# Empty rows of the last tile found from the masks during the last chunk, in a graph attention layer

## The chip, the cores and the metric

One NeuronCore of a Trainium2 chip runs the whole program. The metric is the device time of one execution in microseconds (us); a lower time is better. The engines are TensorE (PE; its weight loads are shown apart, as PEld), VectorE (DVE), ScalarE (ACT), GpSimd (POOL) and SyncE (SP), which issues DMAs.

## The reference

A graph attention layer on 4096 nodes with 128 features, a residual and a layer norm:

```python
h = x @ W                                   # [4096, 128]
s1, s2 = h @ a[:128, 0], h @ a[128:, 0]
e = leaky_relu(s1[:, None] + s2[None, :], 0.2)
att = softmax(where(adj > 0, e, -1e12), axis=1)   # adj: int32, about 1 in 256 is set
y = x + elu(att @ h)
out = (y - mean(y)) / sqrt(var(y) + 1e-5)   # over the 128 features
```

A row of `adj` without any edge gets the same weight for every node, so that its `att @ h` is the mean of `h`.

## The kernel before

The 4096 output rows are worked in 4 **chunks** of 1024 rows, each of 8 **tiles** of 128 rows. A chunk is a sum over 4096 columns in 32 **steps** `k` of 128 columns. In step `k` ScalarE has turned the int32 adjacency into a bf16 mask (`mask_ring`, L529, two steps in one instruction), VectorE makes the weights with one instruction over 128x1024 values (`weigh`, L716: the larger of a row factor `r` and a column factor `q`, cut by the mask to zero where there is no edge), and TensorE multiplies them by `y` for each of the 8 tiles (`add_up`, L1032). `y` has 129 columns: the last one gives the sum of weights of a row. A float32 product of 128x129 shows in the trace as two matmul records with a weight load each.

The weights go into `p_ring`, which has 8 places. So `weigh` of step `k` waits until TensorE has done step `k - 8` (`p_used`). The last 4 steps of the last chunk write into `xT`, which is free by then, and wait for no place. Between its steps of the last chunk VectorE also finishes the chunk before: `totals` behind step 7, `residual` behind step 15, `row_moments` behind step 16, and `normalise` behind step 19, which waits for `rstd` of GpSimd. GpSimd makes `h_new` (L415) from what `totals` wrote.

TensorE takes steps 0 to 19 of the last chunk for all 8 tiles and the last 12 steps (20 to 31) by **groups** of tiles: group 0 is tiles 0 to 2, and groups 1 to 5 are one tile each (tiles 3 to 7). Group 0 waits for the weights of each step; behind its last step all weights are there. The sums lie in PSUM in `last_sums_of(...)`. Groups 3 and 4 write into banks that were read before, and wait for ScalarE's reading (`last_exp_ready`).

Behind the sums of group `g`, in this order on VectorE: `last_totals(g)` writes `floored` (the sum of weights, at least the smallest float), `scale` (its reciprocal) and `empty` (1 where the sum was zero); `last_rows(g)` writes `num = lonely * empty + x` (L935; `lonely` is what a row without an edge adds), `part_sum = min(exp_h, 1) + num` (L941) and `resid = open_h * scale + part_sum` (L947); `last_moments(g)` takes mean and variance (L955, L959). ScalarE gives `open_h` (relu of the sums, L639) when `floored` is there and `exp_h` (L644) when `scale` is there. GpSimd makes `rstd` (L452), ScalarE or, for the last tile, VectorE the result, and SP stores it. Each engine works its instructions strictly in the written order; VectorE goes from `last_moments(g)` to `last_totals(g + 1)`.

Of the kernel before, what the change touches and what calls it, by code (L numbers as in the profile page):

```python
# [84 lines left out]
def gat_layer(nc, x_rows, x_head, x_next, x_c1, x_c2, x_c3, packed, identity, adj, out, r_dram):  # L85
    with ExitStack() as ctx:
# [3 lines left out]
        def sem(name):  # L90
            return ctx.enter_context(nc.semaphore(name))
# [63 lines left out]
        lonely = sb("lonely", [P, P])  # L155
        minus_mean = sb("minus_mean", [P, TILES])
        shift = sb("shift", [P, TILES])

        ps = ctx.enter_context(nc.psum_tensor("ps", [P, 8 * BANK], F32))

# [57 lines left out]
        r_turned_ps = ps[0:STEPS, BANK:BANK + P]  # L218
        hsum_ps = ps[:, 4 * BANK:4 * BANK + P]
        warm_ps = ps[:, 0:WARM]  # L220


        w_landed = sem("w_landed")
# [93 lines left out]
        minus_mean_ready = sem("minus_mean_ready")  # L317
        last_rstd_ready = sem("last_rstd_ready")
        shift_ready = sem("shift_ready")

        block = ctx.enter_context(nc.Block())

# [336 lines left out]
        def _(dve):  # L659
            nc.vector.memset(warm[:], 0.0).then_inc(warm_set, 1)  # L660
            nc.vector.memset(power[:], -0.5)
            nc.vector.memset(ones_sq[:], 1.0)
            nc.vector.memset(eps_col[:], EPS).then_inc(consts_set, 1)

            dve.wait_ge(wa_summed, 1)
# [98 lines left out]
            def early_share():  # L764
# [8 lines left out]
                dve.wait_ge(logs_ready, 3)  # L773
                nc.vector.scalar_tensor_tensor(log_share[:], late_log[:], LOG_CUT, early_log[:], ALU.min, ALU.subtract).then_inc(logs_ready, 1)

            def totals(c, g, before, tiles):

                a = acc(c)
                t = slice(tiles[0], tiles[-1] + 1)
                if c == 0:  # L780
                    dve.wait_ge(early_saved, 1)
                    nc.vector.tensor_tensor(early_sums[:, :, 0:YW], early_sums[:, :, 0:YW], a[:, :, 0:YW], ALU.add).then_inc(early_joined, 1)
                    dve.wait_ge(early_joined, 1)
                    a = early_sums
                nc.vector.tensor_scalar(empty[:, t], a[:, t, P], 0.0, None, ALU.is_equal).then_inc(empty_found, 1)
                dve.wait_ge(empty_found, g + 1)
                nc.vector.scalar_tensor_tensor(total[:, t], empty[:, t], float(N), a[:, t, P], ALU.mult, ALU.add
                                               ).then_inc(total_done, 1)
                dve.wait_ge(hsum_copied, 1)
                if before:  # L790
                    dve.wait_ge(h_new_ready, before)
                for n in tiles:
                    if n == tiles[1]:
                        dve.wait_ge(total_done, g + 1)
                        nc.vector.reciprocal(scale[:, t], total[:, t]).then_inc(scale_ready, 1)
                    u = nc.vector.scalar_tensor_tensor(num[:, n * P:(n + 1) * P], h_sum[:], empty[:, n:n + 1], a[:, n, 0:P],
                                                       ALU.mult, ALU.add)
                u.then_inc(num_ready, 1)
# [62 lines left out]
            for c in range(1, CHUNKS):  # L861
                rows = r[:, c * ROWS:(c + 1) * ROWS]
                dve.wait_ge(r_landed[c - 1], 16)
                for k in range(PAIR * BODY):
                    step = c * STEPS + k
                    if step % PAIR == 0:
                        dve.wait_ge(mask_ready, step // PAIR + 1)
                    dve.wait_ge(p_used, step - P_RING + 1)
                    weigh(rows, k, q[:, k:k + 1])
                    if k == TOTALS_AT:  # L870
                        dve.wait_ge(p_used, c * STEPS)
                        totals(c - 1, c - 1, c - 1, range(TILES))

                def turn_of_steps(turn, between):
                    for k in range(PAIR * BODY):
                        if k % PAIR == 0:
                            dve.wait_ge(mask_ready, turn * BODY + (c * UNITS + k // PAIR + 1))
                        dve.wait_ge(p_used, turn * (PAIR * BODY) + (c * STEPS + k - P_RING + 1))
                        at = turn * (PAIR * BODY) + k
                        weigh(rows, k, q[:, at:at + 1])  # L880
                        if between:
                            between(k)
# [20 lines left out]
            for k in range(STEPS - PAIR * BODY, STEPS):  # L903
                if k % PAIR == 0:
                    dve.wait_ge(mask_ready, c * UNITS + k // PAIR + 1)
                if k < STEPS - LATE:
                    dve.wait_ge(p_used, c * STEPS + k - P_RING + 1)
                weigh(r[:, c * ROWS:(c + 1) * ROWS], k, q[:, k:k + 1], p_of(c, k))
# [10 lines left out]
            def last_totals(g):  # L919
# [5 lines left out]
                nc.vector.tensor_scalar(floored[:, t], last_sums_of(TAIL[g])[:, :, P], TINY, None, ALU.max).then_inc(floor_ready, 1)  # L925
                dve.wait_ge(floor_ready, g + 1)
                nc.vector.reciprocal(scale[:, t], floored[:, t]).then_inc(last_scale_ready, 1)
                nc.vector.tensor_scalar(empty[:, t], floored[:, t], TINY, None, ALU.is_equal).then_inc(last_empty_found, 1)

            def last_rows(g):  # L930

# [28 lines left out]
                u.then_inc(last_moments_ready, 1)  # L960

            for g in range(GROUPS):
                last_totals(g)
                last_rows(g)
                last_moments(g)
            n = TILES - 1
            dve.wait_ge(last_moments_ready, GROUPS)
# [7 lines left out]
        def _(pe):  # L975
# [123 lines left out]
            for g in range(GROUPS):  # L1099
                if LAST_HOME[TAIL[g][0]] == (5, 1):  # L1100
                    pe.wait_ge(last_exp_ready, 2)
                if LAST_HOME[TAIL[g][0]] == (6, 1):
                    pe.wait_ge(last_exp_ready, 3)
                for k in range(STEPS - GROUPED, STEPS):
                    if g == 0:
                        pe.wait_ge(p_ready, c * STEPS + k + 1)
# [27 lines left out]
```

## Time and profile before

| | us |
|---|---|
| median of 3 runs | 252.66 |
| lowest, highest | 252.03, 253.12 |
| the profiled execution, its own time | 252.63 |
| its span, first to last instruction | 250.8 |
| TensorE busy in the span | 244.0 |
| VectorE busy | 218.1 |
| ScalarE busy | 148.8 |
| GpSimd busy | 60.2 |

The profiled execution took 1.8 us more than its span, and 0.03 us less than the median. A record of an instruction can overlap the next one on its engine by some 0.08 us, so what an instruction costs in a row of its like is the distance of two starts, not its length.

### The profile page before, as it was taken

The page shows a single profiled execution, that of the slowest core. Times are in us where ns is not written, and L with a number is a line of the kernel's source. Part 1 is how long each engine was busy: PE and PEld are TensorE (multiplying, and loading weights), DVE is VectorE, ACT ScalarE, POOL GpSimd, SP SyncE. Part 2 cuts the span into 40 slices and gives each one's busy share as a digit, 9 for nine tenths or more (in the row PEclk, how much of TensorE's full clock was granted, in tenths as well). Part 3 has the DMA queues.
Part 4 walks back from the last instruction along what each step waited for, and adds up shares of the span by engine and source line. Part 5 has one row for each costly group of instructions (what it writes and reads, how often), then busy time and mean ns, then how long its engine had stood idle before and what let it go on. Part 6 is the DMA issues. An engine that isn't in the chain of part 4 may idle for free.

```text
span 250.8 us, 5487 instructions
## 1 busy us (share of the span) xinstructions
PE 244.0 (97%) x2142; PEld 241.0 (96%) x2142; DVE 218.1 (87%) x345; ACT 148.8 (59%) x138; POOL 60.2 (24%) x55
## 2 busy tenths in 40 slices
PE   8999999999999999999999999999999999999991
PEld 6899999999999999999999999999999999999991
DVE  1399989999999999997779999996769999997874
ACT  4599989896773096567453844484563753530352
POOL 0003024798004925100005005000003005100252
PEclk9999999999999999999999999999999999999997
DMA  7999999999999479999998696879988495200011
GB/s 216 392 421 359 423 397 365 395 405 426 422 418 423 175 286 371 394 428 429 421 352 307 231 400 248 330 267 417 359 316 304 161 412 189 84 3 0 1 54 33
DMA packets 12723, 75.46 MB, mean 301 GB/s; under 512 B 1424, under 2 KB 2464, under 8 KB 4640
## 3 DMA queue, kind: packets, MB, share of 16 engines
q1 hardware_dynamic: 11088, 69.67, 70.9%
q0 software_dynamic: 1472, 5.26, 5.4%
q10 hardware_dynamic: 144, 0.26, 0.4%
q8 instruction: 13, 0.21, 0.3%
q14 instruction: 6, 0.05, 0.1%
HBM read 73.07 MB, written 2.11 MB: 300 GB/s over the span
## 4 chain that ended last, share of the span: by engine, by line
PE 90%; DVE 3%; ACT 2%; POOL 2%; issue 2%; POOLq 0%; DVEq 0%
PE ps L1032 86%; PE ps L989 2%; PE ps L979 1%; POOL rstd L452 1%; PE ps L1000 1%; DVE resid L947 1%; ACT exp_h L644 1%; DVE stats L955 1%; DVE part_sum L941 0%; ACT early_r L504 0%; ACT res L653 0%; POOL minus_mean L448 0%; DVE p_ring L721 0%; DVE moments L959 0%; POOL var_eps L447 0%
## 5 line engine op out<-in xcount | busy, mean ns | idle before, releaser
L1032 PE MATMUL ps<-y,p_ring 128*128 128x129 f32 (+1 forms) x1984 | 223.9, 275 | 0.3 <-DVE p_ring L721 0.3
L1032 PEld LDWEIGHTS ps<-y,p_ring 128*128 128x128 f32 x1984 | 222.6, 192 | 0.8 <-issue 0.4
L716 DVE SCALAR_TENSOR_TENSOR p_ring<-r,q,mask_ring 128x1024 f32<-128x1024 f32 x108 | 141.3, 1356 | 12.7 <-PE ps L1032 12.6
L529 ACT ACTIVATE mask_ring<-adj_ring 128x2048 bf16<-128x2048 int32 x62 | 117.9, 1909 | 55.6 <-DVE p_ring L716 48.1
L415 POOL TENSOR_TENSOR h_new<-num,scale 128x1024 f32<-128x1024 f32 x3 | 14.4, 4796 | 81.7 <-issue 64.5
L370 POOL TENSOR_TENSOR y<-y 128x512 f32<-128x512 f32 x5 | 8.8, 1779 | 31.1 <-ACT y L516 20.7
L716 DVE SCALAR_TENSOR_TENSOR p_ring<-early_r,early_q,mask_ring 128x1024 f32<-128x1024 f32 x12 | 16.3, 1395 | 0.0
L542 ACT ACTIVATE exp_h<-h_new 128x1024 f32<-128x1024 f32 x3 | 3.2, 1058 | 16.8 <-POOL h_new L415 16.8
L639 ACT ACTIVATE open_h<-ps 128x128 f32<-128x128 f32 (+1 forms) x6 | 1.8, 305 | 13.7 <-DVE floored L925 13.7
L424 POOL TENSOR_SCALAR var_eps<-moments 128x8 f32<-128x8 f32 x3 | 3.5, 1156 | 22.8 <-DVE moments L818 22.8
L989 PEld LDWEIGHTS ps<-weights,xT 128*128 128x128 f32 x64 | 7.9, 198 | 0.8 <-DVE y L683 0.5
L824 DVE TENSOR_SCALAR res<-resid,moments,rstd 128x128 f32<-128x128 f32 x25 | 6.8, 342 | 1.8 <-POOL rstd L428 1.1
L989 PE MATMUL ps<-weights,xT 128*128 128x130 f32 x64 | 8.3, 283 | 0.0
L1032 PE MATMUL ps<-y,xT 128*128 128x129 f32 x64 | 8.1, 275 | 0.0
L428 POOL TENSOR_TENSOR rstd<-var_eps,power 128x8 f32<-128x8 f32 x3 | 7.7, 2550 | 0.2
L1032 PEld LDWEIGHTS ps<-y,xT 128*128 128x128 f32 x64 | 7.6, 192 | 0.0
L402 POOL TENSOR_SCALAR y<-y,drop 128x1032 f32<-128x1032 f32 x2 | 6.9, 3464 | 0.0
L447 POOL TENSOR_SCALAR var_eps<-moments 128x1 f32<-128x1 f32 (+1 forms) x5 | 1.2, 231 | 21.9 <-DVE moments L959 21.7
L721 DVE SCALAR_TENSOR_TENSOR p_ring<-early_r,early_q,mask_ring 128x512 f32<-128x512 f32 (+1 forms) x9 | 5.9, 690 | 0.3
L653 ACT ACTIVATE res<-resid,shift,rstd 128x128 f32<-128x128 f32 x7 | 3.2, 489 | 4.1 <-POOL shift L456 4.1
L475 ACT ACTIVATE x_copy<-xT 128x1024 f32<-128x1024 f32 x4 | 4.2, 1054 | 1.9 <-DMA xT<-x_next 1.9
L814 DVE BATCH_NORM_STATS2 stats<-resid 128x6 f32<-128x128 f32 x24 | 4.9, 277 | 0.0
(110 smaller groups left out, 102.8 us busy)
## 6 DMA issues: line engine op xcount, KB each, us to landing
adj_ring<-adj SPq DMA_DIRECT2D x63, 1024.0 KB, 7.6
x_sb<-x_rows POOLq DMA_DIRECT2D x4, 512.0 KB, 7.5
xT<-x_c SPq DMA_DIRECT2D x3, 512.0 KB, 5.9
r<-r_dram POOLq DMA_DIRECT2D x3, 512.0 KB, 4.3
out<-res POOLq DMA_DIRECT2D x3, 512.0 KB, 6.3
adj_ring<-adj SPq DMA_DIRECT2D x2, 512.0 KB, 7.7
out<-res SPq DMA_DIRECT2D x5, 64.0 KB, 1.6
xT<-x_head ACTq DMA_DIRECT2D x1, 256.0 KB, 3.2
```

The source lines that it names most:

```text
L370: nc.gpsimd.tensor_tensor(y3[:, t, 0:P], y3[:, t, 0:P], f[:, t].unsqueeze(2).broadcast_to([P, Y_GROUP, P]), ALU.mult).then_inc(y_spread, 1)
L402: nc.gpsimd.tensor_scalar(y3[:, t, 0:YW], y3[:, t, 0:YW], drop[:], None, ALU.mult).then_inc(y_dropped, 1)
L415: nc.gpsimd.tensor_tensor(rows_of(h_new, tiles).rearrange("p (n c) -> p n c", c=P), rows_of(num, tiles).rearrange("p (n c) -> p n c", c=P) ...
L428: nc.gpsimd.tensor_tensor(rstd[:, t], var_eps[:, t], power[:, t], ALU.pow).then_inc(rstd_ready, 1)
L475: nc.scalar.activation(x_copy[:], xT[:, c * ROWS:(c + 1) * ROWS], ACT.Identity, accum_out=x_part[:, c:c + 1]).then_inc(xsum_done, 1)
L529: nc.scalar.activation(mask_ring[:, s], adj_ring[:, s], ACT.Relu, scale=OPEN).then_inc(mask_ready, 1)
L716: nc.vector.scalar_tensor_tensor(p_tile, rows, q_col, m, ALU.max, ALU.min).then_inc(p_ready, 1)
L721: return nc.vector.scalar_tensor_tensor(p_ring[:, k, cols], early_r[:, cols], early_q[:, k:k + 1], m, ALU.max, ALU.min)
L814: u = nc.vector.bn_stats(stats[:, n], resid[:, n * P:(n + 1) * P])
L824: u = nc.vector.tensor_scalar(res[:, c % 2, cols], resid[:, cols], moments[:, n, 0:1], rstd[:, n:n + 1], ALU.subtract, ALU.mult)
L989: return nc.tensor.matmul(h_home(t), xT[:, t * P:(t + 1) * P], w_ext, start=True, stop=True)
L1032: m = nc.tensor.matmul(sums_of(c, k, n)[:, 0:YW], p_of(c, k)[:, n * P:(n + 1) * P], y_tile, start=(first and slot == 0), stop=True, skip_g ...
```

## The change

A new tile `any_edge` (128x128, bf16) holds, for the 128 rows of the last tile (tile 7), the largest mask that was seen so far: `see_edges(k)` joins the mask of step `k` to it. It is called in each of the 32 steps of the last chunk, ahead of `weigh`: a copy for step 0 and a `max` of two bf16 tiles for the other 31. One more matmul of TensorE, ahead of group 3, multiplies `any_edge` by a column of ones into one column of PSUM bank 0 (`edges_ps`), which gives a row's sum over its 128 partitions: zero where the row has no edge. VectorE takes `empty` for tile 7 from it and computes `num` for that tile before it turns to the last sums (`lonely_rows_of_last_tile`). `last_totals(5)` no longer writes `empty`, and `final_rows` joins the other way round: first `part_sum = open_h * scale + num`, then `resid = min(exp_h, 1) + part_sum`. Groups 0 to 4 stay as they were.

```diff
@@ -155,6 +155,8 @@
         lonely = sb("lonely", [P, P])
         minus_mean = sb("minus_mean", [P, TILES])
         shift = sb("shift", [P, TILES])
+        any_edge = sb("any_edge", [P, P], BF16)
+        ones_short = sb("ones_short", [P, 1], BF16)
         ps = ctx.enter_context(nc.psum_tensor("ps", [P, 8 * BANK], F32))
@@ -218,6 +220,7 @@
         r_turned_ps = ps[0:STEPS, BANK:BANK + P]
         hsum_ps = ps[:, 4 * BANK:4 * BANK + P]
         warm_ps = ps[:, 0:WARM]
+        edges_ps = ps[:, 0 * BANK + BANK - 1:0 * BANK + BANK]
         w_landed = sem("w_landed")
@@ -317,6 +320,9 @@
         minus_mean_ready = sem("minus_mean_ready")
         last_rstd_ready = sem("last_rstd_ready")
         shift_ready = sem("shift_ready")
+        edges_seen = sem("edges_seen")
+        edges_counted = sem("edges_counted")
+        last_relu_ready = sem("last_relu_ready")
         block = ctx.enter_context(nc.Block())
@@ -660,6 +666,7 @@
             nc.vector.memset(warm[:], 0.0).then_inc(warm_set, 1)
             nc.vector.memset(power[:], -0.5)
             nc.vector.memset(ones_sq[:], 1.0)
+            nc.vector.memset(ones_short[:], 1.0)
             nc.vector.memset(eps_col[:], EPS).then_inc(consts_set, 1)
             dve.wait_ge(wa_summed, 1)
@@ -772,6 +779,15 @@
                 nc.vector.tensor_scalar(early_log[:], early_log[:], LOG_CUT, None, ALU.min).then_inc(logs_ready, 1)
                 dve.wait_ge(logs_ready, 3)
                 nc.vector.scalar_tensor_tensor(log_share[:], late_log[:], LOG_CUT, early_log[:], ALU.min, ALU.subtract).then_inc(logs_ready, 1)
+            def see_edges(k):
+                m = mask_ring[:, (k // PAIR) % MASK_RING, k % PAIR, (TILES - 1) * P:]
+                if k == 0:
+                    nc.vector.tensor_copy(any_edge[:], m).then_inc(edges_seen, 1)
+                else:
+                    dve.wait_ge(edges_seen, k)
+                    nc.vector.tensor_tensor(any_edge[:], any_edge[:], m, ALU.max).then_inc(edges_seen, 1)
             def totals(c, g, before, tiles):
@@ -865,6 +881,8 @@
                     step = c * STEPS + k
                     if step % PAIR == 0:
                         dve.wait_ge(mask_ready, step // PAIR + 1)
+                    if c == CHUNKS - 1:
+                        see_edges(k)
                     dve.wait_ge(p_used, step - P_RING + 1)
                     weigh(rows, k, q[:, k:k + 1])
                     if k == TOTALS_AT:
@@ -877,6 +895,8 @@
                             dve.wait_ge(mask_ready, turn * BODY + (c * UNITS + k // PAIR + 1))
                         dve.wait_ge(p_used, turn * (PAIR * BODY) + (c * STEPS + k - P_RING + 1))
                         at = turn * (PAIR * BODY) + k
+                        if c == CHUNKS - 1:
+                            see_edges(at)
                         weigh(rows, k, q[:, at:at + 1])
                         if between:
                             between(k)
@@ -903,6 +923,7 @@
             for k in range(STEPS - PAIR * BODY, STEPS):
                 if k % PAIR == 0:
                     dve.wait_ge(mask_ready, c * UNITS + k // PAIR + 1)
+                see_edges(k)
                 if k < STEPS - LATE:
                     dve.wait_ge(p_used, c * STEPS + k - P_RING + 1)
                 weigh(r[:, c * ROWS:(c + 1) * ROWS], k, q[:, k:k + 1], p_of(c, k))
@@ -925,7 +946,32 @@
                 nc.vector.tensor_scalar(floored[:, t], last_sums_of(TAIL[g])[:, :, P], TINY, None, ALU.max).then_inc(floor_ready, 1)
                 dve.wait_ge(floor_ready, g + 1)
                 nc.vector.reciprocal(scale[:, t], floored[:, t]).then_inc(last_scale_ready, 1)
-                nc.vector.tensor_scalar(empty[:, t], floored[:, t], TINY, None, ALU.is_equal).then_inc(last_empty_found, 1)
+                if g < GROUPS - 1:
+                    nc.vector.tensor_scalar(empty[:, t], floored[:, t], TINY, None, ALU.is_equal).then_inc(last_empty_found, 1)
+            def lonely_rows_of_last_tile():
+                n = TILES - 1
+                cols = slice(n * P, ROWS)
+                dve.wait_ge(edges_counted, 1)
+                nc.vector.tensor_scalar(empty[:, n:], edges_ps, 0.0, None, ALU.is_equal).then_inc(last_empty_found, 1)
+                dve.wait_ge(last_empty_found, GROUPS)
+                nc.vector.scalar_tensor_tensor(num[:, cols], lonely[:], empty[:, n:], x_sb[:, c % 2, cols], ALU.mult, ALU.add
+                                               ).then_inc(last_x_ready, 1)
+            def final_rows():
+                g, n = GROUPS - 1, TILES - 1
+                cols = slice(n * P, ROWS)
+                dve.wait_ge(last_x_ready, GROUPS)
+                dve.wait_ge(last_open_ready, GROUPS)
+                dve.wait_ge(last_scale_ready, GROUPS)
+                nc.vector.scalar_tensor_tensor(part_sum[:, cols], open_h[:, cols], scale[:, n:], num[:, cols], ALU.mult, ALU.add
+                                               ).then_inc(last_relu_ready, 1)
+                dve.wait_ge(last_relu_ready, 1)
+                dve.wait_ge(last_exp_ready, g + 1)
+                nc.vector.scalar_tensor_tensor(resid[:, cols], exp_h[:, cols], 1.0, part_sum[:, cols], ALU.min, ALU.add
+                                               ).then_inc(last_resid_ready, 1)
             def last_rows(g):
@@ -960,8 +1006,13 @@
                 u.then_inc(last_moments_ready, 1)
             for g in range(GROUPS):
+                if g == GROUPS - 1:
+                    lonely_rows_of_last_tile()
                 last_totals(g)
-                last_rows(g)
+                if g < GROUPS - 1:
+                    last_rows(g)
+                else:
+                    final_rows()
                 last_moments(g)
             n = TILES - 1
             dve.wait_ge(last_moments_ready, GROUPS)
@@ -1101,6 +1152,10 @@
                     pe.wait_ge(last_exp_ready, 2)
                 if LAST_HOME[TAIL[g][0]] == (6, 1):
                     pe.wait_ge(last_exp_ready, 3)
+                if g == 3:
+                    pe.wait_ge(consts_set, 1)
+                    pe.wait_ge(edges_seen, STEPS)
+                    nc.tensor.matmul(edges_ps, any_edge[:], ones_short[:], start=True, stop=True).then_inc(edges_counted, 1)
                 for k in range(STEPS - GROUPED, STEPS):
                     if g == 0:
                         pe.wait_ge(p_ready, c * STEPS + k + 1)
```

**VectorE, steps 27 to 31 of the last chunk.** In the program before, one row is one step (`L716` is `weigh`), and `mean_part` follows:

```order
L716 SCALAR_TENSOR_TENSOR p_ring<-r,q,mask_ring 128x1024 [waits p_used]
L716 SCALAR_TENSOR_TENSOR xT<-r,q,mask_ring 128x1024 [waits mask_ready]
L716 SCALAR_TENSOR_TENSOR xT<-r,q,mask_ring 128x1024
L716 SCALAR_TENSOR_TENSOR xT<-r,q,mask_ring 128x1024 [waits mask_ready]
L716 SCALAR_TENSOR_TENSOR xT<-r,q,mask_ring 128x1024
L911 TENSOR_SCALAR mean_part<-h_sum 128x128 [waits mean_exp_ready]
```

In the changed program (`L790` is the `max` of `see_edges`, `L723` is `weigh`):

```order
L790 TENSOR_TENSOR any_edge<-any_edge,mask_ring 128x128 [waits edges_seen]
L723 SCALAR_TENSOR_TENSOR p_ring<-r,q,mask_ring 128x1024 [waits p_used]
L790 TENSOR_TENSOR any_edge<-any_edge,mask_ring 128x128 [waits edges_seen,mask_ready]
L723 SCALAR_TENSOR_TENSOR xT<-r,q,mask_ring 128x1024
L790 TENSOR_TENSOR any_edge<-any_edge,mask_ring 128x128 [waits edges_seen]
L723 SCALAR_TENSOR_TENSOR xT<-r,q,mask_ring 128x1024
L790 TENSOR_TENSOR any_edge<-any_edge,mask_ring 128x128 [waits edges_seen,mask_ready]
L723 SCALAR_TENSOR_TENSOR xT<-r,q,mask_ring 128x1024
L790 TENSOR_TENSOR any_edge<-any_edge,mask_ring 128x128 [waits edges_seen]
L723 SCALAR_TENSOR_TENSOR xT<-r,q,mask_ring 128x1024
L932 TENSOR_SCALAR mean_part<-h_sum 128x128 [waits mean_exp_ready]
```

Each step has a second instruction, ahead of its `weigh`. In steps 8 to 23 the wait on `p_used` stands on that new instruction; in steps 0 to 7 and 24 to 31 it stays on `weigh`.

**VectorE, from the last instruction of group 4 to the moments of group 5.** Before:

```order
L959 BN_AGGR moments<-stats 128x2 [waits last_stats_ready]
L925 TENSOR_SCALAR floored<-ps 128x1 [waits last_sums]
L927 RECIPROCAL scale<-floored 128x1 [waits floor_ready]
L928 TENSOR_SCALAR empty<-floored 128x1
L935 SCALAR_TENSOR_TENSOR num<-lonely,empty,x_sb 128x128 [waits last_empty_found]
L941 SCALAR_TENSOR_TENSOR part_sum<-exp_h,num 128x128 [waits last_x_ready,last_exp_ready]
L947 SCALAR_TENSOR_TENSOR resid<-open_h,scale,part_sum 128x128 [waits last_open_ready,last_part_ready]
L955 BN_STATS stats<-resid 128x6 [waits last_resid_ready]
L959 BN_AGGR moments<-stats 128x2 [waits last_stats_ready]
```

Changed (`L957` and `L959` are `lonely_rows_of_last_tile`, `L969` and `L973` are `final_rows`):

```order
L1005 BN_AGGR moments<-stats 128x2 [waits last_stats_ready]
L957 TENSOR_SCALAR empty<-ps 128x1 [waits edges_counted]
L959 SCALAR_TENSOR_TENSOR num<-lonely,empty,x_sb 128x128 [waits last_empty_found]
L946 TENSOR_SCALAR floored<-ps 128x1 [waits last_sums]
L948 RECIPROCAL scale<-floored 128x1 [waits floor_ready]
L969 SCALAR_TENSOR_TENSOR part_sum<-open_h,scale,num 128x128 [waits last_scale_ready,last_open_ready,last_x_ready]
L973 SCALAR_TENSOR_TENSOR resid<-exp_h,part_sum 128x128 [waits last_exp_ready,last_relu_ready]
L1001 BN_STATS stats<-resid 128x6 [waits last_resid_ready]
L1005 BN_AGGR moments<-stats 128x2 [waits last_stats_ready]
```

`empty` and `num` have moved ahead of the wait on `last_sums`. Between `scale` and the statistics there were four instructions, and now there are two.

**TensorE, groups 2 and 3.** Before:

```order
L1032 MATMUL ps<-y,p_ring 128x129 x8
L1032 MATMUL ps<-y,xT 128x129 x4
L1032 MATMUL ps<-y,p_ring 128x129 [waits last_exp_ready]
L1032 MATMUL ps<-y,p_ring 128x129 x7
L1032 MATMUL ps<-y,xT 128x129 x4
```

Changed (`L1158` is the new matmul of one column):

```order
L1083 MATMUL ps<-y,p_ring 128x129 x8
L1083 MATMUL ps<-y,xT 128x129 x4
L1158 MATMUL ps<-ones_short,any_edge 128x1 [waits edges_seen,consts_set,last_exp_ready]
L1083 MATMUL ps<-y,p_ring 128x129 x8
L1083 MATMUL ps<-y,xT 128x129 x4
L1083 MATMUL ps<-y,p_ring 128x129 [waits last_exp_ready]
```

The wait on `last_exp_ready` now stands on the new matmul, together with one on `edges_seen`.

## Rows read from the trace of the kernel before

**Rows 1.** The page: TensorE's busy time, and its granted clock in 40 slices.

```profile
PE 244.0 (97%) x2142; PEld 241.0 (96%) x2142; DVE 218.1 (87%) x345; ACT 148.8 (59%) x138; POOL 60.2 (24%) x55
...
PEclk9999999999999999999999999999999999999997
```

**Rows 2.** The page: the chain that ended last, by engine.

```profile
PE 90%; DVE 3%; ACT 2%; POOL 2%; issue 2%; POOLq 0%; DVEq 0%
```

**Rows 3.** Timeline of VectorE, last chunk: start, length, engine, line, operation.

```profile
188.00 1.29 DVE L716 SCALAR_TENSOR_TENSOR p_ring<-r,q,mask_ring 128x1024 f32<-128x1024 f32 x1 [0.43 <-PE ps L1032]
...
191.62 10.24 DVE L716 SCALAR_TENSOR_TENSOR p_ring<-r,q,mask_ring 128x1024 f32<-128x1024 f32 x7
202.30 1.28 DVE L716 SCALAR_TENSOR_TENSOR p_ring<-r,q,mask_ring 128x1024 f32<-128x1024 f32 x1 [0.43 <-PE ps L1032]
...
209.32 3.64 DVE L716 SCALAR_TENSOR_TENSOR p_ring<-r,q,mask_ring 128x1024 f32<-128x1024 f32 x3
213.34 2.14 DVE L824 TENSOR_SCALAR res<-resid,moments,rstd 128x128 f32<-128x128 f32 x8 [0.37 <-POOL rstd L428]
215.40 9.65 DVE L716 SCALAR_TENSOR_TENSOR p_ring<-r,q,mask_ring 128x1024 f32<-128x1024 f32 x8
224.97 4.86 DVE L716 SCALAR_TENSOR_TENSOR xT<-r,q,mask_ring 128x1024 f32<-128x1024 f32 x4
229.75 0.22 DVE L911 TENSOR_SCALAR mean_part<-h_sum 128x128 f32<-128x128 f32 x1
229.88 0.22 DVE L912 TENSOR_SCALAR mean_exp<-mean_exp 128x128 f32<-128x128 f32 x1
230.20 0.29 DVE L915 TENSOR_TENSOR lonely<-mean_part,mean_exp 128x128 f32<-128x128 f32 x1
```

**Rows 4.** The same timeline, three of the seven steps from 191.62 on.

```profile
192.81 2.92 DVE L716 SCALAR_TENSOR_TENSOR p_ring<-r,q,mask_ring 128x1024 f32<-128x1024 f32 x1
...
199.24 1.27 DVE L716 SCALAR_TENSOR_TENSOR p_ring<-r,q,mask_ring 128x1024 f32<-128x1024 f32 x1
200.58 1.28 DVE L716 SCALAR_TENSOR_TENSOR p_ring<-r,q,mask_ring 128x1024 f32<-128x1024 f32 x1
```

**Rows 5.** Timelines of TensorE's weight loads, and of its matmuls.

```profile
228.78 2.76 PEld L1032 LDWEIGHTS ps<-y,xT 128*128 128x128 f32 x24
231.47 0.64 PEld L1032 LDWEIGHTS ps<-y,p_ring 128*128 128x128 f32 x5
...
238.72 1.06 PE L1032 MATMUL ps<-y,xT 128*128 128x129 f32 x8
239.72 2.05 PE L1032 MATMUL ps<-y,p_ring 128*128 128x129 f32 x16
```

**Rows 6.** Timeline of GpSimd in the last chunk, the product for h_new.

```profile
191.85 2.81 POOL L415 TENSOR_TENSOR h_new<-num,scale 128x1024 f32<-128x1024 f32 x1 [32.60 <-issue]
```

**Rows 7.** Timeline of all engines, the last tile's stages.

```profile
244.92 0.18 DVE L959 BATCH_NORM_AGGREGATE moments<-stats 128x2 f32<-128x6 f32 x1
...
245.38 0.16 DVE L925 TENSOR_SCALAR floored<-ps 128x1 f32<-128x1 f32 x1 [0.28 <-PE ps L1032]
...
245.57 0.28 ACT L639 ACTIVATE open_h<-ps 128x128 f32<-128x128 f32 x1 [0.44 <-DVE floored L925]
245.57 0.16 DVE L927 RECIPROCAL scale<-floored 128x1 f32<-128x1 f32 x1
245.66 0.14 DVE L928 TENSOR_SCALAR empty<-floored 128x1 f32<-128x1 f32 x1
...
245.77 0.37 ACT L644 ACTIVATE exp_h<-ps,scale 128x128 f32<-128x128 f32 x1
245.83 0.35 DVE L935 SCALAR_TENSOR_TENSOR num<-lonely,empty,x_sb 128x128 f32<-128x128 f32 x1
246.29 0.29 DVE L941 SCALAR_TENSOR_TENSOR part_sum<-exp_h,num 128x128 f32<-128x128 f32 x1
...
246.62 0.35 DVE L947 SCALAR_TENSOR_TENSOR resid<-open_h,scale,part_sum 128x128 f32<-128x128 f32 x1
```

## The prediction

> **What bounds the kernel now.** I read the page first: TensorE is busy for 97% of the span [rows 1], and the chain that ended last lies on TensorE for 90% of it, with a short tail on VectorE, ScalarE and GpSimd [rows 2]. So an edit matters if it makes TensorE wait, or if it changes what follows its last matmul. The change does both: it adds work on VectorE in the last chunk and shortens the last tile's stages. Hence I read two timelines closely, VectorE's over the last chunk and that of all engines over the last tile.
>
> VectorE over the last chunk [rows 3, 4]. Up to 189 us it waits for TensorE before each `weigh` (0.43 us at 188.00). From then on it is different: it must also do `totals`, `residual`, `row_moments` and `normalise` of the chunk before, and from 191.62 to 230 it has almost no idle time. One `weigh` costs 1.196 us there: eight take 9.65, so (9.65 - 1.28) / 7. TensorE's records are 0.112 us apart (24 weight loads from 228.78 to 231.47 [rows 5]), so it takes 1.79 us for a full step of 16 records but only 0.67 us for one of group 0 with its 6. In its last twelve steps it eats what VectorE has stored up, and its margin is smallest at the end. Of its 24 weight loads of steps 28 to 31 the 19th, the first of step 31, starts at 228.78 + 18 x 0.112 = 230.80. The weights of step 31 are written at 224.97 + 4.86 = 229.83 [rows 3]. The margin is 0.97 us; I take off 0.07 for the signal, a choice, and keep 0.90.
>
> **What is added in the chunk.** 32 small instructions on VectorE, one for each step, each followed by `weigh` on the same queue; what is queued behind them is every later `weigh`, and TensorE waits for those. Those of steps 0 to 7 fall into idle gaps like that of 0.43 us and cost nothing. The 24 of steps 8 to 31 don't.
>
> The price of one: the trace has no bf16 `max` of two tiles. Nearest are three rows of 128x128 float32 [rows 3]: a one-input instruction costs 0.13 us (229.75 to 229.88), recorded as 0.22, so a record is 0.09 longer than the cost; the two-input L915 is recorded as 0.29, so it costs about 0.21. The new one has two inputs, of half the bytes each, so it reads as many bytes as the first. I choose 0.15 us, near the first with a little for the second input, and keep 0.13 and 0.21 as bounds. The extreme low end is 0.09, the distance of two instructions of one column (245.57 to 245.66) [rows 7], as if 128 columns cost no more than one.
>
> The two float32 inputs at 0.21 us are the bound that speaks against the change. The Trainium skill ("VectorE: DVE Perf Modes", the perf-mode tier table) says that `tensor_tensor` runs at twice the rate on bf16 in SBUF and only at the single rate on float32. By it half of the 128 elements' time would fall away: an estimate of 0.14 us instead of 0.21, and a total of 253.7 instead of 255.3; no row here shows a bf16 pair.
>
> What absorbs it, with the price p of one:
> - Step 14 begins 1.34 us behind step 13, 0.14 more than a `weigh` costs, and step 15 begins 1.72 behind step 14, 0.52 more [rows 3, 4]; both wait for TensorE's freeing of a place. That takes up 0.66.
> - `normalise` begins at 213.34, while the three `weigh` ahead of it were through by about 209.32 + 3 x 1.18 = 212.86: it waits 0.48 for GpSimd's `rstd`, which is counted from the moments. The three new instructions in between fill it: 3p, at most 0.48.
> - The margin of step 31: 0.90.
>
> With p = 0.15: 24 x 0.15 = 3.60, less 0.66, less 0.45, less 0.90 leaves TensorE waiting 1.59 us in all, at steps 29 to 31 of group 0. Earlier steps are safe: step 20's weights are there at 215.40 + 1.28 = 216.68, and TensorE comes to it 11 x 0.67 before 230.80, at 223.4. All later groups follow group 0 directly, so the end moves by 1.59. ScalarE's masks don't become late: it is busy for 59% of the span [rows 1] and waits for VectorE's own progress.
>
> **The matmul.** One more on TensorE, ahead of group 3. A float32 record of 129 columns costs 0.112 us; this has one column and one load, so I take at most 0.11. It costs nothing at the end: group 3's last matmul starts at 238.72 + 7 x 0.112 = 239.50, group 4 could start at 239.61 and starts at 239.72 [rows 5], since it waits for ScalarE's reading of a bank. That gap covers 0.11. What it waits for (`edges_seen`) is long done. If the cover is gone it costs 0.11.
>
> **The last tile [rows 7].** Now, on VectorE: `floored` 245.38, `scale` 245.57, `empty` 245.66, `num` 245.83, `part_sum` 246.29, `resid` 246.62 to 246.97. Changed, with the same distances:
> - group 4's moments at 244.92 are followed by `empty` 0.10 later (245.02), `num` 0.17 later (245.19; `empty` to `num` is 245.66 to 245.83) and `floored` 0.26 later (a 128x128 instruction of 0.35 less 0.09), at 245.45. The sums were there for 245.38, so the moved pair costs 0.07 of VectorE's idle 0.28 and more.
> - `scale` and ScalarE's `open_h` at +0.19: 245.64; `open_h` ends 245.92, `exp_h` runs from 245.84 to 246.21.
> - `part_sum` starts 0.04 behind `open_h`, at 245.96, takes 0.35, to 246.31; by then `exp_h` is done. `resid` starts 246.34 and, now of the form of L941, takes 0.29, to 246.63, where it was 246.97.
>
> The gain is 0.34 us; bounds 0.20 (each hand-over 0.05 slower) and 0.41 (`floored` not delayed). Behind it nothing changes: statistics, moments, `rstd`, result and store follow one another.
>
> **Sum.** + 1.59 - 0.34 = + 1.25 us on the profiled execution's 252.63, which is the median of the runs but for 0.03: **253.9 us**.
>
> **Rivals.**
> 1. The `max` costs 0.21 like the float32 pair. 24 x 0.21 = 5.04, less 0.66, 0.48 and 0.90 is 3.00, less 0.34 is + 2.66: 255.3. For it: L915 is the only two-input `TENSOR_TENSOR` of this size. Against: the bytes.
> 2. The other side, not slower: the new instruction hides in the issue of its neighbours. At p = 0.09 it is 2.16 - 0.66 - 0.27 - 0.90 = 0.33, which the last tile gives back: 252.6. That is the point from which it decides (21p = 0.66 + 0.90 + 0.34); below p = 0.074 TensorE never waits and the whole 0.34 stays: 252.3. For it: VectorE's records overlap. Against: even a one-input instruction of this size costs 0.13.
> 3. GpSimd's product. It starts at 191.85 and takes 2.81 us [rows 6], and in it one `weigh` takes 2.92 instead of 1.28 [rows 4]: a stall of 1.64. With more two-input instructions there, VectorE could be held twice: + 1.64, so 255.5. It could also win and lose no time at all, but then step 15 waits for TensorE all the same and starts only 0.15 late, not 8 x 0.15 - 0.66 = 0.54, so it saves 0.4: 253.5. The Trainium skill ("GPSIMD Engine Reference", Key points) says that GpSimd shares its SBUF interfaces with VectorE and contends with instructions of two SBUF inputs; the trace agrees (2.92 against 1.28).
> 4. TensorE's clock. It is granted at the full level until the matmuls end, and falls only in the last slice [rows 1]. TensorE has not been idle within the stretch so far. If its waits at steps 29 to 31 made it fall to the lower of its two levels, the following groups (2.7 us each) would take twice that while it lasts: one group more is 256.6. The waits are 1.6 us in three pieces, so I hold it unlikely.
> 5. The change does not do what it says at the end since ScalarE's `exp_h` comes last and not `part_sum`. Then `resid` would wait for it as `part_sum` did, the gain would fall to 0.1, and the time be 254.1. By the above it ends at 246.21, before `part_sum`'s 246.31, so I give it no chance of its own: it lies in the forecast's span.
>
> **Chances and range.** This kernel's measurement tells a change of about 0.5% (1.26 us) from none. Forecast with p of 0.12 to 0.18, + 0.6 to + 1.9 us: 0.52, half of it above 1.26. Rival 1: 0.20. Rival 2 and what lies between it and the forecast: 0.16. Rivals 3 and 4: 0.08. Faster by more than 1.26, which nothing above can give: 0.04. So slower 0.26 + 0.20 + 0.08 = 0.54, same 0.26 + 0.16 = 0.42, faster 0.04. The range 252.4 to 255.7 reaches nearly to rival 2's 252.3 and takes in rival 1; the likeliest case's own is 253.2 to 254.6.
>
> **What would show it.** In the new trace: 31 `max` records of about 0.24 us with `weigh` starting 0.15 behind each; `weigh` of step 31 ending at about 232.3 instead of 229.83; TensorE idle about 1.6 us in two or three pieces between 229 and 233, for VectorE; the first `floored` near 233.5 instead of 231.94; `resid` of the last tile ending 1.18 us behind the start of `floored` instead of 1.59. I am wrong if TensorE doesn't wait there, if the price of `max` in a row is outside 0.13 to 0.21, or if the last tile's stages take as long as before.

## The result and the profile after

| | before | changed |
|---|---|---|
| median of 11 runs, us | 252.32 | 253.76 |
| lowest to highest | 251.84 to 253.12 | 253.27 to 254.61 |
| profiled execution: span | 250.8 | 251.8 |
| VectorE busy in it | 218.1 | 222.2 |

The ratio is 1.0058 (95% interval 1.0046 to 1.0070): slower by 1.2 to 1.8 us. Step 7's `weigh` starts 0.39 us earlier in the changed kernel's execution (187.61 us) than in that of before (188.00, [rows 3]), by chance of the start; so I compare times counted from there. In the kernel before, the first `floored` is this row, 43.94 us behind that start:

```profile
231.94 0.16 DVE L925 TENSOR_SCALAR floored<-ps 128x3 f32<-128x3 f32 x1 [1.45 <-PE ps L1032]
```

Timeline of VectorE in the changed kernel, last chunk (columns as in [rows 3]; L790 is the `max` of `see_edges`, L723 `weigh`, L840 the result of the chunk before, L946 `floored`):

```profile
187.03 0.22 DVE L790 TENSOR_TENSOR any_edge<-any_edge,mask_ring 128x128 bf16<-128x128 bf16 x1
187.61 1.28 DVE L723 SCALAR_TENSOR_TENSOR p_ring<-r,q,mask_ring 128x1024 f32<-128x1024 f32 x1 [0.36 <-PE ps L1083]
...
192.69 2.92 DVE L723 SCALAR_TENSOR_TENSOR p_ring<-r,q,mask_ring 128x1024 f32<-128x1024 f32 x1
...
202.19 0.21 DVE L790 TENSOR_TENSOR any_edge<-any_edge,mask_ring 128x128 bf16<-128x128 bf16 x1
202.33 1.27 DVE L723 SCALAR_TENSOR_TENSOR p_ring<-r,q,mask_ring 128x1024 f32<-128x1024 f32 x1
...
208.92 0.64 DVE L834 BATCH_NORM_AGGREGATE moments<-stats 128x2 f32<-128x6 f32 x8
...
213.90 2.14 DVE L840 TENSOR_SCALAR res<-resid,moments,rstd 128x128 f32<-128x128 f32 x8 [0.37 <-POOL rstd L434]
...
230.60 0.22 DVE L790 TENSOR_TENSOR any_edge<-any_edge,mask_ring 128x128 bf16<-128x128 bf16 x1
230.74 1.28 DVE L723 SCALAR_TENSOR_TENSOR xT<-r,q,mask_ring 128x1024 f32<-128x1024 f32 x1
...
233.21 0.16 DVE L946 TENSOR_SCALAR floored<-ps 128x3 f32<-128x3 f32 x1 [0.53 <-PE ps L1083]
```

A `max` lies 0.13 to 0.14 us ahead of its `weigh` (202.19 to 202.33, 230.60 to 230.74). Before 189 us it lies in VectorE's wait for TensorE. Later, step 15 has no idle time left ahead of it, where it had 0.43. The result of the chunk before still waits for GpSimd, by the same 0.37 as in [rows 3]. The weights of step 31 end at 232.02, 2.19 us later than in [rows 3], or 2.58 counted from step 7.

TensorE's weight loads of the last four steps of group 0, in the changed kernel:

```profile
228.40 0.75 PEld L1083 LDWEIGHTS ps<-y,xT 128*128 128x128 f32 x6
229.41 0.74 PEld L1083 LDWEIGHTS ps<-y,xT 128*128 128x128 f32 x6 [0.26 <-DVE xT L723]
230.74 0.74 PEld L1083 LDWEIGHTS ps<-y,xT 128*128 128x128 f32 x6 [0.59 <-DVE xT L723]
232.07 0.74 PEld L1083 LDWEIGHTS ps<-y,xT 128*128 128x128 f32 x6 [0.59 <-DVE xT L723]
```

In [rows 5] these 24 loads are one unbroken row. Now steps 29, 30 and 31 wait for VectorE: 0.26, 0.59 and 0.59 us, 1.44 in the records and 1.66 from start to start (a record overlaps the next one by 0.08). The loads come at VectorE's pace, 1.33 us a step (1.196 + 0.133). Each of the last three rows begins 0.05 or 0.06 us behind the end of its `weigh` (step 31: 230.74 + 1.28 = 232.02, and 232.07).

The last tile in the changed kernel, which answers to [rows 7]:

```profile
246.28 0.13 DVE L957 TENSOR_SCALAR empty<-ps 128x1 f32<-128x1 f32 x1
246.44 0.35 DVE L959 SCALAR_TENSOR_TENSOR num<-lonely,empty,x_sb 128x128 f32<-128x128 f32 x1
...
246.71 0.15 DVE L946 TENSOR_SCALAR floored<-ps 128x1 f32<-128x1 f32 x1
...
246.90 0.28 ACT L645 ACTIVATE open_h<-ps 128x128 f32<-128x128 f32 x1 [0.50 <-DVE floored L946]
...
247.09 0.37 ACT L650 ACTIVATE exp_h<-ps,scale 128x128 f32<-128x128 f32 x1
247.26 0.35 DVE L969 SCALAR_TENSOR_TENSOR part_sum<-open_h,scale,num 128x128 f32<-128x128 f32 x1 [0.20 <-ACT open_h L645]
...
247.65 0.32 DVE L973 SCALAR_TENSOR_TENSOR resid<-exp_h,part_sum 128x128 f32<-128x128 f32 x1
```

From `floored` to the end of `resid` it is 1.26 us and was 1.59. This `floored` comes 13.50 us behind the first one, where it was 13.44, so 0.06 is lost there: a gain of 0.27. TensorE's new matmul:

```profile
237.31 1.06 PE L1083 MATMUL ps<-y,xT 128*128 128x129 f32 x8
238.20 0.17 PE L1158 MATMUL ps<-ones_short,any_edge 128*128 128x1 bf16 x1
238.23 2.03 PE L1083 MATMUL ps<-y,p_ring 128*128 128x129 f32 x16
240.10 1.06 PE L1083 MATMUL ps<-y,xT 128*128 128x129 f32 x8
240.99 2.04 PE L1083 MATMUL ps<-y,p_ring 128*128 128x129 f32 x16
```

Group 4 starts at 240.99, 7.78 us behind the first `floored`; before it was 239.72 - 231.94, the same 7.78. So the matmul cost nothing: group 4 waits for ScalarE, whose work goes by the first `floored`. Without the matmul ("joins only" below) the distance is 7.77.

The balance: + 1.66 - 0.27 = + 1.39 us, against 1.44 between the medians.

### The profile page after: what moved, and what is told of

The parts are those of the page before. It is cut to its first block, busy times and chain, and to the rows that moved or that the text cites. A ratio compares the mean times of both kernels' runs of the same rounds, so it can differ in the third digit from the quotient of the medians.

```text
span 251.8 us, 5533 instructions
## 1 busy us (share of the span) xinstructions
PE 244.2 (97%) x2143; PEld 240.6 (96%) x2143; DVE 222.2 (88%) x378; ACT 148.9 (59%) x138; POOL 60.6 (24%) x55
## 4 chain that ended last, share of the span: by engine, by line
PE 72%; DVE 12%; issue 9%; POOL 3%; ACT 2%; DMA 1%; POOLq 0%; DVEq 0%
PE ps L1083 68%; DVE p_ring L723 3%; PE ps L1040 2%; DVE any_edge L790 2%; DVE xT L723 1%; DMA weights<-packed 1%; POOL rstd L434 1%; POOL rstd L458 1%; DVE res L840 1%; DVE num L812 1%; PE ps L1051 1%; DVE resid L993 1%; DVE stats L830 1%; ACT exp_h L650 1%; POOL var_eps L430 1%
## 5 line engine op out<-in xcount | busy, mean ns | idle before, releaser
L723 DVE SCALAR_TENSOR_TENSOR p_ring<-r,q,mask_ring 128x1024 f32<-128x1024 f32 x108 | 142.4, 1356 | 11.2 <-PE ps L1083 11.2
L723 DVE SCALAR_TENSOR_TENSOR p_ring<-early_r,early_q,mask_ring 128x1024 f32<-128x1024 f32 x12 | 16.3, 1395 | 0.0
L1083 PE MATMUL ps<-y,xT 128*128 128x129 f32 x64 | 8.9, 280 | 0.9 <-DVE xT L723 0.8
L840 DVE TENSOR_SCALAR res<-resid,moments,rstd 128x128 f32<-128x128 f32 x25 | 6.8, 343 | 1.8 <-POOL rstd L434 1.1
L790 DVE TENSOR_TENSOR any_edge<-any_edge,mask_ring 128x128 bf16<-128x128 bf16 x31 | 6.7, 217 | 0.0
```

The costliest lines, as they stand in the source:

```text
L723: nc.vector.scalar_tensor_tensor(p_tile, rows, q_col, m, ALU.max, ALU.min).then_inc(p_ready, 1)
L790: nc.vector.tensor_tensor(any_edge[:], any_edge[:], m, ALU.max).then_inc(edges_seen, 1)
L840: u = nc.vector.tensor_scalar(res[:, c % 2, cols], resid[:, cols], moments[:, n, 0:1], rstd[:, n:n + 1], ALU.subtract, ALU.mult)
L1083: m = nc.tensor.matmul(sums_of(c, k, n)[:, 0:YW], p_of(c, k)[:, n * P:(n + 1) * P], y_tile, start=(first and slot == 0), stop=True, skip_g ...
```

## The experiments

Each ratio is to runs of the kernel before on the same chip. "First floored" is counted from the start of step 7's `weigh`, "last tile" from the first `floored` to the end of tile 7's `resid`.

| kernel | joins | first floored | last tile | ratio (95%) |
|---|---|---|---|---|
| before | none | 43.94 | 15.03 | |
| changed | 0 to 31 | 45.60 | 14.76 | 1.0058 (1.0046 to 1.0070) |
| joins only | 0 to 31 | 45.60 | 15.01 | 1.0059 (1.0038 to 1.0080) |
| last tile only | 0 to 7 | 43.94 | 14.73 | 0.9983 (0.9970 to 0.9996) |
| steps 0 to 19 | 0 to 19 | 43.97 | 14.71 | 0.9987 (0.9975 to 1.0000) |
| steps 0 to 7, 20 to 31 | 0 to 7, 20 to 31 | 44.65 | 14.73 | 1.0020 (1.0007 to 1.0032) |
| float32 joins | 0 to 31 | 47.19 | 14.72 | 1.0112 (1.0088 to 1.0135) |
| order only | none | 43.95 | 14.94 | 0.9992 (0.9976 to 1.0008) |
| masks left in the ring | see below | 43.77 | 14.74 | 0.9969 (0.9953 to 0.9985) |
| waits moved | none | 43.84 | 15.03 | 0.9997 (0.9982 to 1.0011) |

**The joins alone.** The changed kernel without the matmul and with the old last stages:

```diff
-                if g < GROUPS - 1:
-                    last_rows(g)
-                else:
-                    final_rows()
+                last_rows(g)
```

> The 32 joins of masks on VectorE alone; the last tile's stages are those of before, and the result of the joins is not used. First theory (a join costs 0.133 us; those of steps 0 to 7 are free; 0.66 us of the others is absorbed where steps 14 and 15 wait for TensorE; nothing where the result of the chunk before waits for GpSimd; a margin of 0.92 us at step 31): weights of step 31 are 2.55 us later within the chunk, TensorE waits 1.6 to 1.7 us in group 0, ratio to before 1.0066. Rival (the loss of the changed kernel comes from its last stages or its extra matmul, not from the joins): ratio 1.000 to 1.002.

Measured: first `floored` + 1.66, last tile as before to 0.02, ratio 1.0059. The loss comes from the joins, all of it. (The 0.27 us that the last tile gives back in the changed kernel shows in the traces only; the two ratios, 1.0058 and 1.0059, can't tell it.)

**Fewer joins, in three places.** `SEEN` is the list of steps whose masks are joined; all other masks are left out, so these kernels can miss an edge and serve to measure time only. In `see_edges`:

```diff
+                if k not in SEEN:
+                    return
```

> The changed kernel with the joins of steps 0 to 7 only; masks of the other 24 steps are left out of the search for empty rows, so rows with no edge in the first 1024 columns are taken as empty. First theory: the 8 joins lie in VectorE's waits and cost nothing, the last tile's stages keep their gain of 0.27 us, no wait of TensorE in group 0, ratio 0.9989. Rival (every join costs about 0.05 us of the total, 1.7 over 32): 8 joins cost 0.4 us and the ratio is 1.0005.

> The changed kernel with the joins of steps 0 to 19 only (masks of steps 20 to 31 are left out of the search). First theory: steps 8 to 15 are late by 8 x 0.133 - 0.66 = 0.40 us, steps 16 to 19 add 0.53, and 0.93 us is just the margin of step 31, so TensorE waits 0.0 to 0.1 us and the ratio is 0.999. Rival (the cost goes by the number of joins, 20 of 32, wherever they stand): 1.0027.

> The changed kernel with the joins of steps 0 to 7 and 20 to 31 only, again 20 joins (masks of steps 8 to 19 are left out of the search). First theory: 12 joins behind the places that absorb, 12 x 0.133 = 1.60 us late at step 31, less the margin of 0.92 is 0.68 us of waiting on TensorE, less 0.27 in the last tile: ratio 1.0016. With no join in steps 17 to 19, GpSimd's two instructions for the chunk before take 1.10 and 2.55 us as before, not 1.37 and 2.68. Rival (the cost goes by the number of joins): the same as for steps 0 to 19, 1.0027 by its own count.

Measured: the joins of steps 0 to 7 cost 0.00 and leave the gain of the last tile, 0.30. The same number of joins, 20, costs 0.03 us where they stand in steps 0 to 19 and 0.71 in steps 0 to 7 and 20 to 31 (expected 0.0 to 0.1, and 0.68). The two intervals of the ratio do not meet. So the cost goes by the place: 8 free, 0.65 us taken up at steps 14 and 15, the rest against the margin of 0.92. With the joins of steps 0 to 7 and 20 to 31, TensorE waits once, for step 31 alone:

```profile
229.38 2.14 PEld L1086 LDWEIGHTS ps<-y,xT 128*128 128x128 f32 x18
232.11 0.74 PEld L1086 LDWEIGHTS ps<-y,xT 128*128 128x128 f32 x6 [0.58 <-DVE xT L724]
```

These runs show what went wrong with the wait for GpSimd. First GpSimd's two instructions for the chunk before in the kernel with no join in steps 17 to 19. Then the kernel with joins in steps 0 to 19, with VectorE's join of step 17, its `weigh` of step 18 and its `weigh` of step 19:

```profile
210.17 1.11 POOL L431 TENSOR_SCALAR var_eps<-moments 128x8 f32<-128x8 f32 x1 [14.91 <-DVE moments L837]
211.36 2.55 POOL L435 TENSOR_TENSOR rstd<-var_eps,power 128x8 f32<-128x8 f32 x1
```

```profile
209.96 0.20 DVE L793 TENSOR_TENSOR any_edge<-any_edge,mask_ring 128x128 bf16<-128x128 bf16 x1
...
211.40 1.28 DVE L724 SCALAR_TENSOR_TENSOR p_ring<-r,q,mask_ring 128x1024 f32<-128x1024 f32 x1
...
212.73 1.28 DVE L724 SCALAR_TENSOR_TENSOR p_ring<-r,q,mask_ring 128x1024 f32<-128x1024 f32 x1
...
210.21 1.37 POOL L431 TENSOR_SCALAR var_eps<-moments 128x8 f32<-128x8 f32 x1 [15.19 <-DVE moments L837]
211.67 2.68 POOL L435 TENSOR_TENSOR rstd<-var_eps,power 128x8 f32<-128x8 f32 x1
```

They take 0.26 and 0.13 us more, together 0.39, where three joins are 0.40. VectorE's idle time ahead of the result stays at 0.37 or 0.38 in both. The three joins did not fill the wait: what is waited for came later by their own time.

That is not three joins running beside GpSimd. The one of step 17 is over (209.96 + 0.20 = 210.16) before `var_eps` starts at 210.21. What stays the same is where GpSimd ends: `var_eps` 0.18 us behind the start of step 18's `weigh` (211.58 and 211.40), `rstd` 0.34 behind the end of step 19's (214.35 and 214.01). The single instructions of all ten traces give these two distances to 0.01, and `normalise` 0.37 behind step 19's `weigh` in all. So in these kernels GpSimd's two instructions end by VectorE's row of `weigh`, and whatever delays that row delays `rstd`. The contention of the two engines that the prediction names would fit, but no run here tests why they end there.

**The price by type.** `any_edge` and the column of ones in float32:

```diff
-        any_edge = sb("any_edge", [P, P], BF16)
-        ones_short = sb("ones_short", [P, 1], BF16)
+        any_edge = sb("any_edge", [P, P])
+        ones_short = sb("ones_short", [P, 1])
```

> The changed kernel with any_edge in float32 (and a float32 matmul to count), so that a join reads one float32 and one bf16 tile. Theory 1 (a pair of bf16 tiles goes at twice the rate of any other pair): a join costs 0.20 to 0.21 us instead of 0.133, step 31 is 24 x 0.2 - 0.66 = 4.1 us late, TensorE waits 3.2 us, ratio 1.0117. Theory 2 (0.133 us is the fixed cost of any two-input instruction of this size): same as the changed kernel, 1.0058.

Measured: a join of a float32 and a bf16 tile costs 0.20 us instead of 0.133:

```profile
231.60 0.28 DVE L790 TENSOR_TENSOR any_edge<-any_edge,mask_ring 128x128 f32<-128x128 f32 x1
231.80 1.28 DVE L723 SCALAR_TENSOR_TENSOR xT<-r,q,mask_ring 128x1024 f32<-128x1024 f32 x1
```

(The row shows the first input's type only.) First `floored` + 3.25, expected 3.2; slower by 1.12%, expected 1.17. GpSimd's two instructions take 1.51 and 2.75, 0.61 more than before for three joins of 0.20: the same at another size. The difference of 0.067 us is near 64 of 128 element times. An estimate of one element's time, if `weigh` and this join have the same fixed part, is (1.196 - 0.20) / (1024 - 128) = 0.0011 us, and 64 of them are 0.071. The Trainium skill ("VectorE: DVE Perf Modes", the perf-mode tier table) has `tensor_tensor` at twice the rate on bf16 and at the single rate on float32, both in SBUF. The bf16 pair at 0.133 us agrees; the mixed pair at 0.20 goes like float32.

**The order of the last two sums alone.** The kernel before, for the last group:

```diff
+                if g == GROUPS - 1:
...
+                    nc.vector.scalar_tensor_tensor(part_sum[:, cols], open_h[:, cols], scale[:, n:], num[:, cols], ALU.mult, ALU.add
...
+                    nc.vector.scalar_tensor_tensor(resid[:, cols], exp_h[:, cols], 1.0, part_sum[:, cols], ALU.min, ALU.add
```

> The kernel before with only the last tile's two sums in the other order (open_h and scale first, exp_h last); empty and num are still made from the last sums. Theory 1 (the gain comes from empty and num being out of the way, the order only makes use of it): part_sum still has to follow num, resid ends 0.05 to 0.1 us earlier, ratio 0.9997. Theory 2 (the order alone gives the gain, since ScalarE's exp_h comes last): 0.27 us, 0.9989.

Measured: the last tile is 0.09 us shorter, not 0.27; the whole time can't tell (0.9976 to 1.0008). So of the last tile's 0.30, 0.09 comes with the order alone, and the other 0.21 only when `empty` and `num` are out of the way too. These two in the old order were not measured, so the split is by difference.

**A version that keeps the gain.** The masks of steps 24 to 31 are the last in their ring, so they stay. They are joined behind the last step, when VectorE waits for group 0. Steps 20 to 23 are copied in two instructions, and the sums of steps 0 to 19 in PSUM say the rest. The matmul stands ahead of group 4, and `empty` and `num` of the last tile are made in group 4's wait for ScalarE. The core of it:

```diff
+                if k in (20, 22):
+                    s, a = (k // PAIR) % MASK_RING, k - 20
+                    nc.vector.tensor_copy(four_seen[:, a:a + PAIR], mask_ring[:, s, :, last]).then_inc(edges_seen, 1)
...
+                for half in range(2):
+                    nc.vector.tensor_tensor(four_seen[:, 2 * half:2 * half + 2], four_seen[:, 2 * half:2 * half + 2], mask_ring[:, half, :, last], ALU.max
...
+                nc.vector.tensor_copy(so_far[:], last_sums_of(TAIL[-1])[:, 0, P:P + 1]).then_inc(so_far_kept, 1)
...
+                nc.vector.tensor_scalar(empty[:, n:], edges_ps, so_far[:], 0.0, ALU.add, ALU.is_equal).then_inc(last_tile_empty, 1)
```

> Empty rows of the last tile from three sources: the sums of steps 0 to 19 that stand in PSUM since before the groups, copies of the masks of steps 20 to 23 (two instructions in the steps), and the masks of steps 24 to 31, which stay in their ring and are joined behind the last step while VectorE waits. empty and num of the last tile are made in group 4's wait for ScalarE, the matmul stands ahead of group 4. Theory: steps are 0.28 us late at most, below the margin of 0.92, so TensorE doesn't wait in group 0; first floored within 0.1 us of before; the last tile gains 0.27 to 0.34 us; ratio 0.9987. Rival (whatever is added to VectorE behind step 7 ends on the path, 0.9 us here, or delays the first floored): 1.001 to 1.003.

Measured: 252.05 us against 252.72, ratio 0.9969 (0.9953 to 0.9985): faster than the kernel before by 0.15% to 0.47%, and so than the changed one. It is the lowest ratio here, but its interval overlaps that of the kernel with joins of steps 0 to 7. The expected 0.9987 lies just outside. The traces account for 0.46 us up to the last `resid`, or 0.18%, which is inside; what the median has beyond that they do not show. (In the profiled execution the stretch from the end of the last result to the end of the span was 2.32 us, for 2.05 before, so its span is shorter by less than 0.46.) VectorE behind its last step:

```profile
230.21 0.29 DVE L958 TENSOR_TENSOR lonely<-mean_part,mean_exp 128x128 f32<-128x128 f32 x1
230.53 0.49 DVE L800 TENSOR_TENSOR four_seen<-four_seen,mask_ring 128x256 bf16<-128x256 bf16 x2
230.95 0.15 DVE L803 COPY so_far<-ps 128x1 f32<-128x1 f32 x1
231.06 0.49 DVE L806 TENSOR_TENSOR four_seen<-four_seen,mask_ring 128x256 bf16<-128x256 bf16 x2
231.52 0.16 DVE L969 TENSOR_SCALAR floored<-ps 128x3 f32<-128x3 f32 x1
```

The work lies where VectorE stood idle for 1.45 us before, and TensorE's loads of steps 28 to 31 are one row again. The last tile's `resid` ends 17.73 us behind the first of those loads, where it was 246.97 - 228.78 = 18.19: 0.46 us earlier. 0.36 of that is the last tile (`floored` to `resid` 1.23 for 1.59). The other 0.10 I had not expected: the last tile's `floored` itself comes earlier (16.50 behind the first load, for 16.60), since the first `floored` starts 0.04 us behind TensorE's last record, not 0.20, and group 4's wait for ScalarE is gone.

**Where the 0.10 came from.** The kernel before with two waits taken off the first `floored`:

```diff
+            dve.wait_ge(h_new_ready, c)
+            dve.wait_ge(x_landed[c % 2], 16 * (c // 2 + 1))
             nc.vector.tensor_tensor(lonely[:], mean_part[:], mean_exp[:], ALU.add).then_inc(lonely_ready, 1)
             dve.wait_ge(lonely_ready, 1)
-            dve.wait_ge(x_landed[c % 2], 16 * (c // 2 + 1))
...
-                if g == 0:
-                    dve.wait_ge(h_new_ready, c)
```

> The kernel before with two long-fulfilled waits (for h_new and for the rows of x) moved from the first floored to the instruction ahead of it, so that the first floored waits for the sums and for lonely only. In the version that leaves masks in the ring the first floored had two waits instead of four and started 0.03 us behind TensorE's last record of group 0, where it is 0.20 us before and in the changed kernel. Theory 1 (the extra waits cost 0.17 us behind the sums): first floored 0.03 us behind that record, the last tile's resid ends about 0.1 us earlier, since group 4 of TensorE waits for ScalarE no longer, ratio 0.9996. Theory 2 (VectorE starts later because it has been idle, not because of the waits): no change, 0.20 us, ratio 1.0000.

Measured, with TensorE's last row of group 0 in the kernel before and in this one, and this one's `floored`:

```profile
228.90 2.84 PE L1032 MATMUL ps<-y,xT 128*128 128x129 f32 x24
```

```profile
229.11 2.84 PE L1031 MATMUL ps<-y,xT 128*128 128x129 f32 x24
232.06 0.16 DVE L924 TENSOR_SCALAR floored<-ps 128x3 f32<-128x3 f32 x1 [1.36 <-PE ps L1031]
```

`floored` starts 0.11 us behind the row's end (231.95), where it was 0.20 (231.94 and 231.74). That is between the two theories: taking two fulfilled waits off it gave 0.09. The version above has as many waits on its first `floored` as this one and starts it 0.04 behind, so 0.07 remain that the number of waits does not explain. In that version VectorE had just ended another instruction and here it had been idle; whether that is the reason no run shows. The end of `resid` counted from the first load of step 28 is 18.09, 0.10 earlier as expected. Group 4 still waits for ScalarE (its first load starts at 239.84, 0.05 behind the end of `exp_h`), but 0.12 us instead of 0.22: from group 3's first load of `xT` to group 4's first load it is 1.01, before 1.11, where other groups have 0.89. In whole runs none of this is visible (0.9982 to 1.0011).

## Why the prediction was right, and which step was not

- **Where it is lost.** Joins on VectorE behind step 7, through the margin of step 31 to TensorE in group 0. Right: TensorE's waits of 0.26, 0.59 and 0.59, and the joins alone give the whole loss.
- **Price of a join.** 0.15, chosen between 0.13 and 0.21; it measured 0.133, the cost of the one-input float32 row. Over 24 joins that is 0.41 us too much.
- **What absorbs: steps 14 and 15.** 0.66 predicted. In the run with steps 0 to 19 the twelve joins behind step 7 cost 12 x 0.133 = 1.60, and step 31 is late by 0.95, so 0.65 was absorbed; the other run with 20 joins, 12 of them behind these steps, has TensorE 0.71 late, for 0.03 here.
- **What absorbs: the wait for `rstd`.** This step was wrong. I wrote that three joins fill it, 0.45 us; they filled nothing. GpSimd's two instructions ended later by as much, and the wait stayed 0.37. I had named the contention of the two engines for GpSimd's large product and not for this place.
- **The margin.** 0.90; measured 2.58 - 1.66 = 0.92.
- Together TensorE waited 1.66 us, for 1.59: the price too high by 0.41 and the absorption too high by 0.45 nearly cancelled. That is luck, and so is the closeness of the total, 253.9 for 253.76. With the measured price and the `rstd` step as I had it, TensorE's waits would have come out at 3.19 - 0.66 - 0.40 - 0.90 = 1.23; with all terms as measured it is 3.19 - 0.65 - 0.92 = 1.62, and 0.04 are left open.
- **The last tile.** 0.34 predicted, 0.27 measured, with 0.06 for the moved pair (0.07 predicted). `part_sum` starts 0.08 behind `open_h`, for 0.04, and `resid` took 0.32 instead of 0.29 in that execution; in the five others with these stages it took 0.29 and the gain was 0.29 to 0.32.
- **The matmul.** Nothing, as predicted.
- **Rivals.** The single rate for the `max` is what the float32 version does: + 1.12% there. The absorbed case did not occur: 0.133 is above the turning point of 0.09, which with nothing absorbed by `rstd` would be 1.90 / 24 = 0.08. One `weigh` still took 2.92 us beside GpSimd's product, once and not twice; the product took 3.07 us for 2.81 and ended 1.84 behind the start of step 9's `weigh`, as before. ScalarE's `exp_h` did not come last: it ended at 247.46 and `part_sum` at 247.61. The granted clock is 1.00 from 228 to 234 us, where the three short waits of TensorE lie, and from there to 246, so they did not lower it. The page of the changed kernel has it in 40 slices, and it falls in the last one:

```profile
PEclk9999999999999999999999999999999999999998
```

## What to carry to other kernels

An engine with 13% idle time can have none in the stretch that counts: before adding to it, find the step at which its consumer has the least margin and count what is added ahead of that step, less the waits that lie between. An idle gap that waits for another engine is not room when that engine's instructions end by one's own, as here: what is put in may make the other one late by the same time. Work that is needed only at the end often can wait until its engine stands still; here the data were still in the ring.

## What the hardware showed unexpectedly

GpSimd's instructions beside a row of VectorE's two-input ones ended at a fixed place in that row and not by a length of their own: 0.18 us behind the start of one `weigh` and 0.34 behind the end of the next, in all ten traces. So 3 joins of 0.133 us in the row made them 0.39 us longer, and 3 of 0.20 made them 0.61 longer, although the first join was over before they began. And two waits that had long been fulfilled, queued on the same instruction as the one that counts, put its start 0.09 us later.
